# Matmuls in TensorE's two waits between a router and its first expert block

**Profile.** One profiled execution on the slowest core, in us unless ns is written; L12 is line 12 of the kernel. 1 busy time (PEld: TensorE's weight loads), 2 busy tenths in 40 slices (PEclk: granted clock), 3 DMA queues, 4 the chain that ended last, 5 costly groups with the idle time before them and its releaser, 6 DMA issues. The chain is left out here.

```text
span 3109.5 us, 46978 instructions
## 1 busy us (share of the span) xinstructions
PE 2713.6 (87%) x17744; PEld 1856.0 (60%) x17744; DVE 1674.5 (54%) x2976; ACT 1408.1 (45%) x2589; POOL 1287.2 (41%) x834
## 2 busy tenths in 40 slices
PE   7999999799599964888885899998999999878993
PEld 5665656465599962454453555664665565447993
DVE  3544444433455544666674567667657657632334
ACT  6867675431144422665553344444434434223441
POOL 3656565401155530111111466656656656302331
PEclk9999999899599986999997899999999999978997
DMA  2000000010387754443321000000000000014663
GB/s 82 1 1 1 1 1 1 23 58 1 103 233 233 234 176 100 93 77 61 78 34 57 11 11 21 11 9 23 8 11 8 17 8 7 11 65 170 214 213 121
DMA packets 156719, 200.95 MB, mean 65 GB/s; under 512 B 29264, under 2 KB 123728, under 8 KB 156496
## 3 DMA queue, kind: packets, MB, share of 16 engines
q1 hardware_dynamic: 146496, 175.61, 20.1%
q0 software_dynamic: 8064, 22.03, 2.4%
q10 hardware_dynamic: 1936, 0.30, 0.1%
HBM read 166.96 MB, written 27.79 MB: 63 GB/s over the span
## 5 line engine op out<-in xcount | busy, mean ns | idle before, releaser
L2586 POOL TENSOR_TENSOR c_es<-c_es,c_E 128x1024 f32<-128x1024 f32 x186 | 443.9, 2386 | 170.8 <-ACT c_E L2691 156.5
L2788 DVE TENSOR_REDUCE c_half_max<-bank 128x2 f32<-128x1024 f32 x256 | 312.9, 1222 | 195.6 <-PE bank L2993 190.1
L1606 ACT ACTIVATE e_hT<-bank,e_b1s 128x256 f32<-128x256 f32 x336 | 159.7, 476 | 344.3 <-PE bank L1633 343.9
L1644 PE MATMUL bank<-e_w2s,e_hT 128*128 128x256 f32 x1344 | 303.5, 379 | 0.0
L2691 ACT ACTIVATE c_E<-bank 128x1024 f32<-128x1024 f32 x256 | 249.2, 1025 | 102.7 <-PE bank L3019 102.7
L1644 PEld LDWEIGHTS bank<-e_w2s,e_hT 128*128 128x128 f32 x1344 | 249.0, 190 | 30.6
L3032 PE MATMUL bank<-c_E,c_V 128*64 128x512 f32 x1024 | 253.5, 617 | 0.0
L1986 POOL TENSOR_TENSOR t_A<-t_keys_r,t_wT 128x512 f32<-128x512 f32 x64 | 65.4, 1054 | 391.0 <-ACT t_wT L2062 391.0
L1714 DVE TENSOR_TENSOR e_w1l<-e_w1s,e_w1h 128x2048 fp32r<-128x2048 f32 x42 | 96.3, 2292 | 242.2 <-ACT e_w1h L1596 242.1
L3019 PE MATMUL bank<-c_q_split,c_k_split 64*128 64x512 f32 x1536 | 220.4, 391 | 0.0
L251 POOL TENSOR_TENSOR a_es<-a_es,a_E 128x1024 f32<-128x1024 f32 x64 | 151.8, 2372 | 141.1 <-ACT a_E L331 136.2
(11 more groups left out here) (370 smaller groups left out, 5810.4 us busy)
## 6 DMA issues: line engine op xcount, KB each, us to landing
e_w1s<-in_dram SPq DMA_DIRECT2D x42, 1024.0 KB
e_w2s<-in_dram SPq DMA_DIRECT2D x42, 1024.0 KB, 6.6
e_row<-in_dram SPq DMA_DIRECT2D x88, 128.0 KB, 5.7
e_fetched<-y_rows SPq DMA_DIRECT2D x16, 512.0 KB, 7.5
t_QS<-t_parts SPq DMA_DIRECT2D x64, 128.0 KB, 4.6
t_KS<-t_parts SPq DMA_DIRECT2D x64, 128.0 KB, 6.0
c_w_raw<-in_dram SPq DMA_DIRECT2D x64, 128.0 KB, 2.3
c_ctx<-in_dram SPq DMA_DIRECT2D x4, 1024.0 KB, 12.7
```

The costliest lines, as they stand in the source:

```text
L1606: act.activation(hT[:, f, :], h_bank(f), ACT.Gelu, bias=b1s[:, u, f:f + 1]).then_inc(hT_ready, 1)
L1644: i = pe.matmul(bank[:, 4 + 2 * u + t, 0:D], hT[:, f, t * P:t * P + P], w2s[:, u, f, :], start=(f == 0), stop=(f == FC - 1))
L2586: pool.tensor_tensor(into, into, chunk, ALU.add).then_inc(es_ready, 1)
L2788: dve.tensor_reduce(half_max[:, u % 4, :], bank[:, 4:6, :], AX.X, ALU.max, negate=True).then_inc(half_ready, 1)
```

**Old kernel.**

| | before |
|---|---|
| time, median of 3 runs | 3115.76 us (3104.79 to 3126.02) |
| the profiled execution: its time | 3111.17 us |
| the profiled execution: span | 3109.5 us |
| TensorE busy | 2713.6 us (87%) |
| VectorE busy | 1674.5 us (54%) |
| ScalarE busy | 1408.1 us (45%) |
| GpSimd busy | 1287.2 us (41%) |
| mean granted TensorE clock | 0.928 |

**Task.**

```python
logits = x_flat @ router_w                       # 2048 tokens, 8 experts
gate_vals, gate_idx = jax.lax.top_k(logits, 2)
gate_w = jax.nn.softmax(gate_vals, axis=-1)
h = gelu(x_flat @ w1[e] + b1[e])                 # 256 -> 1024
out = h @ w2[e] + b2[e]                          # 1024 -> 256
y = sum over the two chosen experts of gate_w * norm(x_flat + out)
```

**Modification.** A new helper issues float32 matmuls of the 128 x 128 identity with itself into columns 0 to 127 of bank 7. In both routers 70 of them stand between `count` and `gather_lists`, and 80 behind `gather_lists`, ahead of the transposes of the first expert block. They wait for no semaphore and signal none. Nothing reads what they write.

```diff
+    def keep_running(self, g, pe, count):
+
+        for _ in range(count):
+            pe.matmul(g.bank[:, 7, 0:P], g.ident[:, :], g.ident[:, :], start=True, stop=True)
+
...
@@ l0_router, on_tensor @@
         slots.count(g, pe)
+        slots.keep_running(g, pe, 70)
         slots.gather_lists(g, pe)
+        slots.keep_running(g, pe, 80)
...
```

**Outcome.** About level: a run takes 0.44% more time than it did.

| | before | with the fills |
|---|---|---|
| time, median | 3115.66 us (10 runs, 3104.79 to 3126.02) | 3130.49 us (10 runs, 3119.48 to 3137.49) |
| ratio to before | | 1.0044, 95% interval 1.0025 to 1.0062 |
| the profiled execution's span | 3109.5 us | 3130.4 us |
| mean granted clock | 0.928 | 0.935 |

What follows compares the result with a forecast made beforehand. TensorE, until then waiting in both routers, was to become what ends last: 20.4 us of overrun less 1.0 us of transposes and 4.1 us of expert matmuls, +15 us, giving 3131 us, range 3117 to 3149.

Steps and rivals of the forecast that it cites:

- Each added matmul is two instructions: In both routers' fills: a plain float32 matmul is two instructions, as each of the two counting products shows as x2.
- The cost of one: In both routers' fills: one added matmul takes 0.23 us at 2.4 GHz and 0.44 us at 1.2 GHz.
- The overrun: In both routers, counting to transposes: the fills outlast both waits and TensorE ends last, +9.3 and +11.1 us.
- The start at 1.2 GHz: At the start of filling in each router: an estimated 5 us at the low clock, adding 2.4 us.
- What is given back: At the first expert block: 0.5 us of transposes per router, 2.3 + 1.8 us of expert matmuls starting at 2.4 GHz.
- The sum: Over both routers: 20.4 us of overrun, less 1.0 of transposes and 4.1 of expert matmuls, gives +15 us.
- Nothing downstream absorbs it: After the routers: TensorE is busy throughout the expert blocks that follow, so nothing absorbs the rest of the loss.
- The other side: Both routers: at one 0.115 us instruction per matmul, fills end inside their waits, time near 3104 us; no separate chance given.
- The feared case: Both routers: 128-column matmuls do not lift the clock, 66 us per router, about 3195 us; no separate chance given.

**Why the prediction was right.**

**The outcome and its main cause.** The change made the kernel slower by 0.44% (3130.49 against 3115.66 us; 3131 were forecast). TensorE had two waits in each router: 13.38 and 12.61 us for VectorE's lists, and 10.94 and 9.84 us for the gathered rows. The added matmuls last longer than these: the 70 took 16.55 and 17.08 us, the 80 took 17.95 and 19.21 us. TensorE was then the last to be ready, and the transposes of the first expert block began 37.9 and 40.0 us behind the counting products instead of 31.3 and 29.5 us. What the higher clock gave back was less. Nearly all of the loss came from the 80: the 70 made the list products start 3.0 and 4.3 us later, but these then took 3.3 and 2.9 us less at the higher clock.

The runs with other fills bear this out. The measure is a stretch in each router, from the first counting product to the first product with the second expert weights; it took 43.34 and 40.89 us before. With the 70 matmuls alone the two stretches grew by 0.9 us together, with the 80 alone (20.41 us in a wait of 10.94 us) by 13.1 us, with both by 11.9 us. With the fills cut to 50 and 43 matmuls, about the length of the waits, the stretches shrank by 8.0 us and the kernel took 3105.23 us, 0.9978 of before; with both fills doubled the stretches grew by another 66.7 us.

**Each added matmul is two instructions.** This step was right and decided the sign. The prediction read it from the counting products, where two products show as four instructions; the trace after has 600 more for 300 calls. With transposes of the identity in their place, one instruction each, the same counts of 70 and 80 ended inside the waits, and the kernel took 3106.82 us, 0.9978 of before.

**The cost of one.** Forecast 0.23 us at 2.4 GHz; measured 17.95/80 = 0.224 us (the 80 of the first router, from their start to the transposes). Over 150 matmuls this makes 0.9 us less in each router.

**The overrun.** Forecast +9.3 and +11.1 us until the transposes, measured +6.5 and +10.6 us. Besides the price of one matmul, two terms of it were off. The start at 1.2 GHz was put at 5 us, costing 2.4 us in each router; in the first router the clock rose about 2 us into the fill and the start cost 0.9 us (16.55 us for 140 instructions that take 15.7 at 0.112), in the second 1.4 us (17.08 us). And the clock was taken to stay up once it had risen; in the second router it fell again during the last of the list products, for about 3.4 us (0.62 and 0.52 in two stretches of 2 us), at a cost of 1.6 us (19.2 instead of 17.95 us for the fill, 3.9 instead of 3.6 for the list products).

**What is given back.** Forecast 0.5 us of transposes in each router and 2.3 + 1.8 us of expert matmuls. Measured: from the transposes to the first expert matmul 2.20 instead of 2.72 us in both, and from there to the first product with the second weights 5.73 us in both, instead of 8.09 and 7.51: 2.4 and 1.8 us.

**The sum.** Forecast +15.3 us. In the stretches of the profiled executions it is 6.5 + 10.6 - 1.0 - 4.1 = +11.9 us (rounded parts), by the medians of ten runs +14.8 us (its interval, +7.8 to +19.3 us, holds both). That the median lies so near the forecast owes something to luck: the part of the span outside the two stretches was between 3020.5 and 3039.9 us in the profiled executions of the eight kernels, without an order by added work, so a difference of 3 us between trace and median says nothing.

**Nothing downstream absorbs it.** Right: from the first product with the second weights to the last of the same layer, TensorE took 293.38 us before and 293.79 us after in the first mixture, 241.13 us in both in the second.

**The other side.** The strongest case for a faster kernel was that each added matmul costs one instruction, so that both fills end inside their waits, near 3104 us. The change did not meet the condition, but the case is real. With transposes, which do meet it, the kernel took 3106.82 us (3115.62 beside it), and with 50 and 43 matmuls 3105.23 us (3113.29 beside it). The gain came short of this case because the clock fell again: with the transposes the list products took 5.81 and 7.01 us, not 3.7. The feared case, that such matmuls do not lift the clock, did not come: it rose in every fill. (Its price was also summed too low: 66 us of fills and 7.0 us of list products, against 31.3 and 29.5 us from counting to the transposes, give about 3201 us, not 3195.)

**Open.** The kernels with 35 and 40 matmuls and with the transposes gained more by the medians (5.6 and 8.8 us) than the stretches of their one profiled execution show (0.4 and 0.6 us). Part of it may be the choice of the execution: the profiled one was the slowest of its kernel both times (3125.52 us of ten with a median of 3110.07; 3115.80 us of eight with a median of 3106.82). In both, too, the gathered rows of the second router came 11.4 and 11.1 us behind the list products instead of 9.84, and no run shows why.

**What to carry to other kernels.**

Filling a wait of TensorE to hold its clock pays only while the fill delays what follows by less than the clock gives back. Here the clock could give about 6 us in each router by an estimate from the rows (list products 3.7 instead of 7.0 us, transposes 0.6 instead of 1.1, first expert matmuls 5.7 instead of 8.1 or 7.5), and every matmul beyond the end of the wait went onto the time in full: 150 more in each router added 34.8 and 31.9 us.

So count a fill in instructions as the trace shows them (a float32 matmul is two, a transpose one), price it at the higher clock, and fit it to the shortest wait it stands in: here 0.224 us each into 12.6 and 9.8 us. Then add what a start at the low clock costs: 43 matmuls took 11.3 us and not 9.7, because the clock had fallen ahead of them. An end that comes too soon gives the gain away again: where the last 4.67 us of the first wait stayed idle, the clock was down when the list products came, and they took 7.02 us as before.

**What the runs showed of the hardware.**

- Transposes lifted the clock just as matmuls did: within 70 transposes of a 128 x 128 float32 tile it went from 0.50 (over the first 4.3 us) to 0.97 (over the rest), and they took 10.12 us. The Trainium skill, page TensorE: Matmul & The Clock Gate, section Part 4: PE-mode transpose, says that a transpose does not count as busy for the clock. This trace does not agree with it, and the measurement decides; the page's own timings there are of bf16 tiles, these transposes are float32.
- The clock also fell while TensorE was busy without a break. During the last of 32 list products of 38 columns it fell, and it was 0.62 and 0.52 in two stretches of 2 us that begin there; in the kernel with fills of 50 and 43 it fell during the 46-column list products, of which the first sixteen took 1.96 us and the next sixteen 3.61 us. In the first router of the changed kernel the same products left it up, so it doesn't happen each time.
- The clock is not the same in each execution of a kernel: over the ten runs with 35 and 40 matmuls its mean was between 0.928 and 0.938, and the time between 3125.52 and 3098.55 us. The self-attention of layer 1, which is the same in all eight kernels, took between 478.40 and 491.46 us in their profiled executions. A change of 10 us in two short stretches is therefore read from the stretches; the span of a single profiled execution (20.9 us more here, 11.9 of them in the stretches) would have overstated it.
